# Gathering every expert row of every tile, with rows laid out as (head, token of a quarter tile)

## The edit

- The dense tiles go, with all their steps, the transposed table in SBUF and the reloads of the table; all 32 tiles are gathered, 1024 gathers instead of 864.
- A gather now holds one quarter of a tile's tokens: its 128 rows are (4 heads x 32 tokens) for one of the 8 ranks. The dot products need the normed input in that layout too: it is written to DRAM and read back four times (`spread_h`).
- The merge of a gather is a 128x32 weight block into one strip of 32 PSUM partitions; four gathers of a group fill four strips. ScalarE makes the 128x32 block from a spread copy of the shares (`spread_shares`), scaled by the SiLU. Similarities are also computed in 32-column strips, so that rows come out as (head, token of a quarter tile).
- The bounds operand goes, and the index is clamped to the last row: every slot is fetched. The ring has 12 groups instead of 6.
- MLP matmuls work on pairs of tiles (256 columns instead of 128). SiLU and weight follow the products by one segment and the merge by two.

```diff
-DENSE_TILES = 5
-PERIOD = 5
-BLOCKS = 8
+PAIR = 2
+SILU, WEIGHT, MERGE = 1, 1, 2
+UP, UP_SILU, GATE = (-1, 4, 7, 12), 2, 2
+DOWN, FINISH = (16, 20), (18, 22)
...
-    RING = 6
-    DIAGS = 3
+    RING = 12
+    DIAGS = 4
...
+            def spread_h(i):
...
+                sp.dma_start(h_rows[i % 2, :, :], h[:, i % 2, :]).then_inc(h_stored[i % 2], 16)
+                sp.wait_ge(h_stored[i % 2], 16 * (i // 2 + 1))
+
+                need(sp, dots_ready, GROUPS * (i - HS + 1))
+                for hd in range(HEADS):
+                    sp.dma_start(h_rep[QUAD * hd:QUAD * (hd + 1), i % HS, :, :],
+                                 h_rows[i % 2, :, :].rearrange("(j t) d -> t j d", t=QUAD)).then_inc(rep_loaded[i % HS], 16)
...
-            for c in G:
-                pool.wait_ge(idx_ready, c.i + 1)
+            for c in range(B):
+                pool.wait_ge(idx_ready, c + 1)
                 for g in range(GROUPS):
-                    n = GROUPS * c.i + g
+                    n = GROUPS * c + g
                     need(pool, rows_used, n - RING + 1)
                     hold(pool, pool_held)
                     for j in range(GS):
                         pool.indirect_dma_start(
                             rows[:, GS * (n % RING) + j, :], None, table,
-                            bass.IndirectOffsetOnAxis(ap=idx[:, c.i % 2, GS * g + j:GS * g + j + 1], axis=0),
-                            bounds_check=LAST - 1, oob_is_err=False).then_inc(gathered[n % RING], 16)
+                            bass.IndirectOffsetOnAxis(ap=idx[:, c % 2, TOPK * j + g:TOPK * j + g + 1], axis=0)).then_inc(gathered[n % RING], 16)
...
+            def spread_shares(i, hf):
+
+
+                need(dve, weight_ready, GROUPS * (i - 1) + 4 * hf + 4)
+                share = pv[:, i % 2, :].rearrange("p (j g) -> p g j", g=GROUPS)[:, 4 * hf:4 * (hf + 1), :]
+                dve.tensor_tensor(shares_on[:, hf, :, :].rearrange("p (g j) t -> p g j t", j=HEADS),
+                                  quad_ident[:, :].unsqueeze(1).unsqueeze(1).broadcast_to([P, 4, HEADS, QUAD]),
+                                  share.unsqueeze(3).broadcast_to([P, 4, HEADS, QUAD]), ALU.mult).then_inc(shares_ready, 1)
...
+            def weights_of(n):
+                c, g = divmod(n, GROUPS)
+                act.wait_ge(silu_ready, n + 1)
+                act.wait_ge(shares_ready, 2 * c + g // 4 + 1)
...
+                for j in range(GS):
+                    made = act.activation(weight[:, n % DIAGS, j, :], shares_on[:, g // 4, GS * (g % 4) + j, :], ACT.Copy,
+                                          scale=silu[:, c % 2, GS * g + j:GS * g + j + 1])
+                made.then_inc(weight_ready, 1)
...
             def experts(n):
...
-                for j in range(0 if g == 0 else 1, GS + 1):
-                    s = GS * g + j
-                    up = last_sb[:, D:2 * D] if s == 0 else rows[:, GS * (n % RING) + j - 1, D:2 * D]
-                    made = pe.matmul(ps_g[:, 0:D], diag[:, n % DIAGS, j - 1, :] if j else diag_last[:, :], up,
-                                     start=(s == 0), stop=(s == SLOTS))
+                for j in range(GS):
+                    made = pe.matmul(sum_of(c)[QUAD * j:QUAD * (j + 1), :], weight[:, n % DIAGS, j, :],
+                                     rows[:, GS * (n % RING) + j, D:2 * D], start=(g == 0), stop=False)
                 made.then_inc(rows_used, 1)
```

More of the change, by code:

```diff
@@ L98, in gated_block @@
     LAST = EXPERTS - 1
-    XS = EXPERTS // NKEYS
-    XC = XS // BLOCKS
-    RING = 6
-    DIAGS = 3
+    RING = 12
+    DIAGS = 4
+    X1S = 6
+    HS = 3
     QUAD = 32
[L104 to L173, removed]
@@ L177, in gated_block @@
[L177 to L192, removed]
@@ L193, in gated_block, with tile_at, part_at @@
-    assert len(ends) == len(maxima) == B and len(gates) == 2 * B
+    SUMS_AT_ONCE = 2
+    PAIRS_OF = B // PAIR
+    assert GROUPS == PARTS == 8 and P == HEADS * QUAD and GS == HEADS and B % PAIR == 0 and FILLS * PAIR == PARTS
+    BEGIN, END = NORM_X, GROUPS * B + FINISH[1] + 1
+    def tile_at(t, place):
+        i, rest = divmod(t - place, GROUPS)
+        return i if rest == 0 and 0 <= i < B else None
+    def part_at(t, later):
+        for q in range(FILLS):
+            b, rest = divmod(t - UP[q] - later, GROUPS * PAIR)
+            if rest == 0 and 0 <= b < PAIRS_OF:
+                return b, q
+        return None
@@ new lines, in end_at, with group_at @@
+    def end_at(t, places):
+        for k in range(PAIR):
+            b, rest = divmod(t - places[k], GROUPS * PAIR)
+            if rest == 0 and 0 <= b < PAIRS_OF:
+                return PAIR * b + k
+        return None
+    def group_at(t, later):
+        return t - later if 0 <= t - later < GROUPS * B else None
+    a_fill = {}
+    for t in range(BEGIN, END):
+        if part_at(t, 0) is not None:
+            a_fill["gate", part_at(t, 0)] = len(a_fill)
+        if tile_at(t, TURN) is not None:
+            a_fill["turn", tile_at(t, TURN)] = len(a_fill)
@@ L338, in gated_block @@
         silu_ready = sem("silu_ready")
-        w_ready = sem("w_ready")
-        diag_ready = sem("diag_ready")
-        rows_cleared = sem("rows_cleared")
+        shares_ready = sem("shares_ready")
+        weight_ready = sem("weight_ready")
+        h_stored = [sem("h_stored0"), sem("h_stored1")]
+        rep_loaded = [sem(f"rep_loaded{k}") for k in range(HS)]
         rows_used = sem("rows_used")
@@ L364, in bank_of, with x1_of, sum_of @@
-        def bank_of(k):
-            return ps_sim[k % 2], s_ready[k % 2], s_taken[k % 2], s_fill[k % 2]
-        def mlp_key(n, hf):
-            return ("mlp", n.dense, n.i, hf)
+        down_ready = sem("down_ready")
+        finished = sem("finished")
+        h_rows = nc.dram_tensor("h_rows", [2, P, D], F32, kind="Internal").ap()
+        block = stack.enter_context(nc.Block())
+        def x1_of(i):
+            return x1[:, i % X1S, :]
+        def sum_of(i):
+            return ps_sum[i % SUMS_AT_ONCE][:, 0:D]
@@ L378, in store @@
-            def store(n):
-                sp.wait_ge(d_finished if n.dense else g_finished, n.i + 1)
-                k = ends[n]
-                sp.dma_start(out[n.at, :, :], o_sb[:, k % 2, :]).then_inc(stored[k % 2], 16)
-            def table_turned(k):
-                sp.wait_ge(a_ready, a_fill["table", k] + 1)
-                sp.wait_ge(u_ready, u_fill["table", k] + 1)
-            def load_down(k):
-                if k > 1:
-                    table_turned(k - 2)
-                sp.dma_start(up_sb[:, k % 2, :, :],
-                             table[512 * k:512 * (k + 1), 0:D].rearrange("(x p) d -> p x d", p=P)).then_inc(block_loaded[k % 2], 16)
@@ L436, in _ @@
-            for k in range(2):
-                sp.wait_ge(stored[k], 16 * (B // 2))
+            for t in range(BEGIN, END + 2):
+                i = tile_at(t, SUMS)
+                if i is not None and i + 2 < B:
+                    load(i + 2)
+                i = tile_at(t, NORM_H)
+                if i is not None:
+                    spread_h(i)
+                i = end_at(t, FINISH)
+                if i is not None:
+                    store(i)
+            for k in range(X1S):
+                sp.wait_ge(stored[k], 16 * len(range(k, B, X1S)))
@@ L500, in z_stats, with norm_x @@
-            def z_stats(n):
-                dve.wait_ge(g_copied, n.at + 1)
-                attn_chain.did(dve.bn_stats(bn[:, 2, :], ps_gz[:, D:2 * D]))
-                need(dve, x1_ready, n.at)
-                dve.scalar_tensor_tensor(out=y_sb[:, :], in0=ctx_sb[:, n.at % 2, :], scalar=gains[:, 0:1],
-                                         in1=x_sb[:, n.at % 2, :], op0=ALU.mult, op1=ALU.add).then_inc(xc_used, 1)
+            def norm_x(i):
+                dve.wait_ge(x_loaded[i % 2], 32 * (i // 2 + 1))
+                mean, rstd = normed(attn_chain, x_sb[:, i % 2, :], 0)
+                need(dve, p_ready, i)
+                dve.tensor_scalar(xn[:, :], x_sb[:, i % 2, :], mean, rstd, ALU.subtract, ALU.mult).then_inc(xn_ready, 1)
@@ L508, in z_stats @@
+            def z_stats(i):
+                dve.wait_ge(gz_copied, i + 1)
+                attn_chain.did(dve.bn_stats(bn[:, 2, :], gz_copy[:, i % 2, D:2 * D]))
+                need(dve, x1_ready, i - 1)
+                dve.scalar_tensor_tensor(out=y_sb[:, i % 2, :], in0=ctx_sb[:, i % 2, :], scalar=gains[:, 0:1],
+                                         in1=x_sb[:, i % 2, :], op0=ALU.mult, op1=ALU.add).then_inc(xc_used, 1)
                 attn_chain.settle_apart()
+                need(dve, avg_ready, 2 * i - 1)
@@ L545, in residual @@
+            def residual(i):
+                dve.wait_ge(att_ready, i + 1)
+                dve.wait_ge(xc_used, i + 1)
+                if i >= X1S:
+                    dve.wait_ge(stored[i % X1S], 16 * (i // X1S))
                 attn_chain.settle()
[L546 removed]
```

(252 more changed lines are left out.)

679 lines of the change are left out of this document (132 added, 547 removed).

## The computation

```python
x = x + tanh(g_xattn) * xattn(layernorm(x), ctx, ctx, ...)     # x: 32 tiles of 128 tokens x 256
x = x + tanh(g_ffn) * ffn(layernorm(x), ...)

def ffn(h, Wq, keys, down_embed, up_embed, Wg, Wu, Wd):         # 4 heads, 128 keys, top 8
    q = (h @ Wq.T) split in 2 halves x 4 heads x 64
    sim = einsum('pbthn,hkpn->pbthk', q, keys)
    sx, ix = top_k(sim[0], 8);  sy, iy = top_k(sim[1], 8)
    scores, pk = top_k(all 64 sums sx + sy, 8)
    indices = (ix * 128 + iy) at pk         # 0 .. 16383; the tables have 4096 rows: clamped to the last
    w = silu(einsum('btd,bthkd->bthk', h, down_embed[indices])) * softmax(scores)
    experts = einsum('bthk,bthkd->btd', w, up_embed[indices])
    return silu(h @ Wg.T) * (h @ Wu.T) @ Wd.T + experts
```

## Baseline

| | |
|---|---|
| time, median of 3 | 1322.61 us (1321.92 to 1322.81) |
| profiled execution, its time / span | 1327.25 / 1325.5 us |
| TensorE (PE) busy | 1148.2 us, 87% |
| weight loads (PEld) busy | 973.3 us, 73% |
| VectorE (DVE) busy | 1008.3 us, 76% |
| GpSimd (POOL) busy | 920.6 us, 69% |
| ScalarE (ACT) busy | 563.4 us, 43% |
| granted TensorE clock, mean | 0.968 of full speed |

### One profiled run, no edit

One profiled execution on the slowest core, in us unless ns is written; L12 is line 12 of the kernel. 1 busy time (PEld: TensorE's weight loads), 2 busy tenths in 40 slices (PEclk: granted clock), 3 DMA queues, 4 the chain that ended last, 5 costly groups with the idle time before them and its releaser, 6 DMA issues. The chain is left out here.

```text
span 1325.5 us, 22839 instructions
## 1 busy us (share of the span) xinstructions
PE 1148.2 (87%) x6360; PEld 973.3 (73%) x6360; DVE 1008.3 (76%) x5131; ACT 563.4 (43%) x1505; POOL 920.6 (69%) x876
## 2 busy tenths in 40 slices
PE   5487878899888889988798998889889997988998
PEld 3376567787776788877677787768778875877887
DVE  5877786778778777878877876887787688777653
ACT  1243344544335364434446443344543434454342
POOL 3777566677756776776677677666767766676774
PEclk9698899999999999999999999989999999999999
DMA  4333132233321222422222232321223232112332
GB/s 163 110 90 94 51 87 57 54 94 95 92 75 50 57 62 73 116 79 84 59 56 53 75 107 79 86 66 50 59 71 107 80 87 64 44 44 54 80 96 67
DMA packets 109728, 101.52 MB, mean 77 GB/s; under 512 B 47597, under 2 KB 84589, under 8 KB 109153
## 3 DMA queue, kind: packets, MB, share of 16 engines
q0 software_dynamic: 69120, 57.72, 17.3%
q1 hardware_dynamic: 40048, 42.21, 10.1%
q10 hardware_dynamic: 432, 0.14, 0.0%
HBM read 264.64 MB, written 4.19 MB: 203 GB/s over the span
## 5 line engine op out<-in xcount | busy, mean ns | idle before, releaser
L454 POOL DMA_INDIRECT rows<-in_table,idx x864 | 907.8, 1051 | 392.4 <-issue 262.2
L1068 PE MATMUL ps_g<-rows,diag 128*128 128x256 f32 x1728 | 426.5, 391 | 54.0 <-ACT diag L885 54.0
L885 ACT ACTIVATE diag<-consts_sb,w 128x128 f32<-128x128 f32 x864 | 275.3, 389 | 413.2 <-DVE w L712 413.1
L1068 PEld LDWEIGHTS ps_g<-rows,diag 128*128 128x128 f32 x1728 | 327.4, 196 | 123.1 <-ACT diag L885 68.5
L702 DVE CUSTOM_DVE_ANT_0 products<-h,rows 128x256 f32<-128x256 f32 x864 | 345.5, 416 | 23.6 <-DMA rows<-in_table,idx 17.9
L1032 PE MATMUL ps_sim<-wk_sb,ht_g 128*128 128x512 f32 x216 | 107.1, 641 | 24.1 <-ACT ht_g L866 12.5
L1044 PE MATMUL ps_u<-ht_g,wu_sb 128*128 128x128 f32 x864 | 111.6, 285 | 15.2 <-DVE mlp_m L720 15.2
L1044 PEld LDWEIGHTS ps_u<-ht_g,wu_sb 128*128 128x128 f32 x864 | 106.4, 201 | 16.2 <-DVE mlp_m L720 16.2
L1044 PE MATMUL ps_a<-ht_g,wg_sb 128*128 128x128 f32 x864 | 107.5, 278 | 0.0
L1044 PEld LDWEIGHTS ps_a<-ht_g,wg_sb 128*128 128x128 f32 x864 | 104.9, 194 | 2.0
L1054 PE MATMUL ps_g<-wd_sb,mlp_m 128*128 128x256 f32 x432 | 102.9, 381 | 0.0
(11 more groups left out here) (139 smaller groups left out, 1384.5 us busy)
## 6 DMA issues: line engine op xcount, KB each, us to landing
up_sb<-in_table SPq DMA_DIRECT2D x48, 512.0 KB
rows<-in_table,idx POOLq DMA_INDIRECT x864
x_sb<-in_x SPq DMA_DIRECT2D x32, 128.0 KB, 2.4
ctx_sb<-in_ctx SPq DMA_DIRECT2D x32, 128.0 KB, 2.8
out_y<-o_sb SPq DMA_DIRECT2D x32, 128.0 KB
wg_sb<-in_wg_t SPq DMA_DIRECT2D x1, 1024.0 KB, 8.3
wu_sb<-in_wu_t SPq DMA_DIRECT2D x1, 1024.0 KB, 10.2
wd_sb<-in_wd_t SPq DMA_DIRECT2D x1, 1024.0 KB, 12.0
```

The lines of the kernel that those rows point to most:

```text
L454: pool.indirect_dma_start(rows[:, GS * (n % RING) + j, :], None, table, bass.IndirectOffsetOnAxis(ap=idx[:, c.i % 2, GS * g + j:GS * g + j ...
L885: made = act.activation(diag[:, n % DIAGS, j - 1, :] if j else diag_last[:, :], ident, ACT.Copy, scale=w[:, c.i % 2, GS * g + j:GS * g + j ...
L1068: made = pe.matmul(ps_g[:, 0:D], diag[:, n % DIAGS, j - 1, :] if j else diag_last[:, :], up, start=(s == 0), stop=(s == SLOTS))
```

## A guess before measuring

Supply of gathered rows was taken as the bound: first gather at 45 us, 1024 x 1.30 = 1331, tail 12, 0.02 per gather, about 1405; less 10 for the bounds operand, 1395 us. Range 1290 to 1470 us, 8 times in 10.

## Timing with the edit

The kernel now needs 15.0% more time.

The changed kernel takes 1524.06 us, median of 9 (1516.35 to 1528.19), against 1324.8 us before: 1.150 times as long, 95% interval 1.147 to 1.152.

The account below looks back on a forecast made before the run.

Parts of the forecast that it names:

- the one on the transfer: DMA transfer of gathered rows: fetching all slots lands 268 MB, at most 80% of the engines' time, so it should hide.
- The forecast's bound: DMA engines' time for all fetched rows: at most 80%, by the rate of 57.72 MB landed in 17.3%.
- 45 us to the first gather: Start of the gathers on GpSimd: first one at about 45 us, since more attention work stands ahead of it.
- 1024 steps: Gathers on GpSimd: 1024 x 1.30 us = 1331 us, of which the 160 added ones are 208 us.
- a tail of 12: End of the kernel: 12 us added to the sum as a tail.
- the slow gathers: Gathers on GpSimd: 0.02 us added per gather for slow ones, mean 1.05 us against a median of 1.00.
- the last 10 us: Gathers without the bounds operand: each may shorten a little, so 10 us come off, 1405 to 1395 us.
- the supply of rows: Opening claim: gathered rows bound the kernel, gathers on GpSimd starting 1.30 us apart, 1.00 busy and 0.30 gap.
- its waits would vanish: GpSimd's waits for TensorE to free the ring, 112.6 us before, would vanish, saving about 110 us.
- 506 us if not: Merges on TensorE: 1024 slots take 506 us if strips do not overlap, a quarter if they do.
- The rival named beforehand: Gathers without bounds operand step below 1.2 us, TensorE out of the way, kernel near 1270 us; faster given 0.2.

## Afterwards

### Why the prediction was wrong

- **Forecast and outcome.** Slower was forecast, at 1395 us, in a range up to 1470; it was slower, at 1524 us. The step that failed was the one on the transfer: that the fetched bytes, more than four and a half times as many, would hide behind the gathers' issue, since at the old rate they would take at most 80% of the DMA engines' time, "though three quarters of it reads one single row". That half sentence held the cause, and it was left without a price. By the old rate the rows would take 1067 us of each DMA engine (268.50 / 57.72 x 17.3% x 1325.5 us); they took 1263 us (82.6% of 1529.2), and the other queue, which the forecast did not count, 136 us more.
- **The main cause: reads of one row.** Three quarters of the slots have an index past the table and are clamped to its last row, so about 97,000 of 131,072 fetches read the same 2 KB (with those rows left out again, 69.46 of the 268.50 MB landed). With the table lengthened by 127 copies of that row, one address per partition, and nothing else changed, the kernel took 1386.6 us instead of 1524.1: 137 of the 199 us of loss. Per row, the software queue took 154 ns of an engine's time with the single row (82.6% x 1529.2 us x 16 / 131072) and 114 ns with the copies (67.7% x 1381.8 us x 16 / 131072). The forecast's bound came from the kernel before, which had skipped those rows, and gave 130 ns; no row of its trace could show a repeated one.
- **How it became time.** With the single row the transfer ran at 206 to 208 GB/s with 92 to 95% of the DMA engines' time in use. On the chain of work that ended last, the gathers took 11 to 28 us to land; VectorE got the products and so the next indices late, and GpSimd waited some 144 us for indices. With the copies the gathers on that chain landed in 4 to 6 us, and those waits were 1 us.
- **The volume by itself.** The kernel before, made to fetch all slots, took 1351.0 us with the single row and 1328.0 us with the copies, against 1325 us as it was; a row took 144 ns with the single row and 113 with the copies (58.8% x 1325.5 us x 16 / 110592). So there too it was the repeated address and hardly the bytes.
- **The rest of the loss: 62 us, GpSimd.** With the copies the kernel is still 1.047 times as long. GpSimd's gathers ran from 48.3 to 1367.0 us without a pause, 1.288 us each, and set the time. Leaving out a quarter of them, and with them a quarter of the transfer, with all other work kept, brought 1078.6 us. Fewer bytes alone do not bring that: with the skipping put back, a quarter of the bytes and as many gathers, each 0.05 us longer, took 1451.6 us. The forecast had summed just this: 45 us to the first gather (48.3), 1024 steps (1.30 taken; 1.25 back to back, 1.29 with the slow ones among them) and a tail of 12 (14.8). Its 1395 us is within 1% of the 1386.6 us that the kernel takes once the single row is out of the way, and part of that is luck. For the slow gathers the sum took 0.02 us each, where the mean and median that it named, 1.05 and 1.00 us, give 0.05; with that its terms come to about 1430 us (as written they make 1409, not 1405, before the last 10 us are taken off). Against it, going without the bounds operand saved some 50 us and not 10.
- **What bounded the kernel before.** The forecast opened with the supply of rows as the bound. The runs do not bear that out: when the kernel before fetched all slots, from the copies, its gathers were 0.05 us shorter and the time did not fall (1328.0 against 1325 us); GpSimd waited longer for TensorE instead, 148.5 us against 112.6. TensorE, 90% busy between 200 and 600 us, is the likelier bound there, but no run took work off it alone.
- **TensorE.** The forecast that its waits would vanish held: GpSimd waited 4.3 us for it instead of 112.6. Whether the lighter merges or the doubled ring did that was not separated. The merges took 210.8 us for 2048 matmuls, 103 ns each, against 426.5 us for 1728 before, 247 ns each, at a mean granted clock of 0.725 instead of 0.968: the four strips do run beside each other, as the forecast had allowed (506 us if not, a quarter of that if fully). The Trainium skill, "TensorEngine Tiling (Array Packing)", section "Tiling Modes", says that tiles work independently; these rows agree. But that saving could not outweigh 160 gathers more on GpSimd, which set the time once the single row was out of the way.
- **The rival named beforehand** was a gather that starts less than 1.2 us after the one before, for want of the bounds operand, and 1270 us for the kernel. The operand is worth 0.05 us (1.00 to 0.95 us, the gap of 0.30 unchanged): 51 us in 1024 gathers, not enough. Put back into the changed kernel, with the skipping of rows, it gave 1451.6 us: free of the transfer limit, but with 1.34 us for a gather.

Left open: where in the path the repeated reads queue up, how few copies would do, and whether indices formed earlier would have hidden part of the slow transfer. The runs show only that 128 copies in one stretch of 256 KB do as well as rows spread over the whole table (1386.6 and 1386.3 us).

### What to carry to other kernels

When many indices are clamped to one value, the gather turns into thousands of reads of one address: look at how the indices are spread before pricing bytes, skip such rows, or give each partition its own copy of the row. Before work is moved from one engine to another, multiply the count by the receiving engine's own step: 1024 gathers at 1.288 us are 1319 us, which with 48 us ahead of them and 15 behind is more than the whole kernel took before (1325 us), whatever TensorE gained. And a loop in which late data delay the next addresses can turn a transfer that is nearly full into waits on every engine, so that no engine looks like the limit, as here, where none was more than 66% busy.

### What the runs showed of the hardware

- With three quarters of the fetches on one row of 2 KB, a fetched row took on average a third more of a DMA engine's time than with 128 copies of it: 154 against 114 ns, and 144 against 113 ns in the kernel before. The Trainium skill's "DMA: Bandwidth & Descriptors", section "Latency and other measured facts", reports copies that slow to half at large power-of-two row pitches, with HBM channels as an unverified reason. No run here has such pitches. These runs show a slowdown with one address; they do not show its mechanism.
- Skipped rows are not free for GpSimd: a gather that leaves out three quarters of its rows was busy 1.00 us, one that fetches all of them 0.95 us, in the kernel before as in the changed one. The runs do not part the skipping from the operand that asks for it.
- TensorE's mean granted clock was lower where TensorE was less busy: 0.968 at 87% busy before, 0.725 at 56% after, 0.752 at 60% with the copies, 0.821 at 75% with a quarter of the gathers left out, all between its two levels (1.2 and 2.4 GHz, 0.5 and 1.0 here). It did not set the changed kernel's time: GpSimd waited 4.3 us for TensorE.
